# Value products of attention: one key tile in each step, or two in every second step

**Profiler page.** How to read it: one execution, slowest core, us unless ns; L and a number is a source line. 1 busy time by engine, 2 the same in 40 slices (tenths; PEclk the granted TensorE clock), 3 DMA queues, 4 the chain that set the end, 5 groups by cost and what they waited for, 6 DMA issues and landing times. The chain is left out here.

```text
span 2408.8 us, 43163 instructions
## 1 busy us (share of the span) xinstructions
PE 1915.0 (80%) x14227; PEld 824.3 (34%) x14228; DVE 1598.1 (66%) x2055; ACT 1422.9 (59%) x2133; POOL 999.9 (42%) x838
## 2 busy tenths in 40 slices
PE   6937888888888888888888888888872660999990
PEld 3502222222222222222222222222221540777770
DVE  4548888888888888888888888888803670333332
ACT  2215777777777777777777777777771330333330
POOL 2036465564655646556465564655600115000005
PEclk9957999999999999999999999999996665999995
DMA  9845455454554545545455554554407883011106
GB/s 291 265 113 161 128 150 148 146 150 141 150 144 150 150 142 150 147 147 150 141 150 149 150 145 141 150 150 147 133 4 227 278 260 112 29 35 33 35 31 214
DMA packets 345876, 345.49 MB, mean 143 GB/s; under 512 B 29296, under 2 KB 329536, under 8 KB 344944
## 3 DMA queue, kind: packets, MB, share of 16 engines
q1 hardware_dynamic: 330656, 310.79, 43.6%
q10 hardware_dynamic: 10496, 16.78, 2.2%
q0 software_dynamic: 4560, 15.80, 2.0%
HBM read 182.85 MB, written 160.22 MB: 142 GB/s over the span
## 5 line engine op out<-in xcount | busy, mean ns | idle before, releaser
L688 DVE TENSOR_REDUCE a_top<-a_ring 128x2 f32<-128x1024 f32 x1024 | 1245.6, 1225 | 292.8 <-PE a_ring L591 269.1
L646 ACT ACTIVATE a_p<-a_ring 128x1024 f32<-128x1024 f32 x1024 | 1049.7, 1027 | 354.5 <-PE a_ring L579 347.4
L603 PE MATMUL a_o<-a_p,a_v 128*32 128x512 f32 x4096 | 546.4, 605 | 22.8 <-ACT a_p L646 15.7
L591 PE MATMUL a_ring<-a_kl,a_q 48*128 48x512 f16 x2048 | 405.3, 392 | 154.3 <-ACT a_p L646 134.0
L543 POOL TENSOR_TENSOR a_tree<-a_tab 128x1024 f32<-128x1024 f32 x64 | 151.8, 2372 | 688.3 <-ACT a_tab L655 688.3
L545 POOL TENSOR_SCALAR a_tree<-a_tree 128x1024 f32<-128x1024 f32 (+2 forms) x192 | 325.9, 1697 | 16.8
L655 ACT ACTIVATE a_tab<-a_side 128x385 f32<-128x385 f32 x512 | 249.5, 487 | 75.0 <-PE a_side L615 74.9
L579 PE MATMUL a_ring<-a_q,a_kl 54*128 54x512 f16 (+3 forms) x1280 | 237.7, 351 | 7.9 <-DVE a_top L688 7.9
L573 PE MATMUL a_ring<-a_ident,a_bias 128*128 128x128 f32 x1472 | 238.3, 286 | 1.6 <-DVE a_top L688 1.6
L579 PE MATMUL a_ring<-a_q,a_kr 54*128 54x512 f16 (+3 forms) x1152 | 232.5, 348 | 4.7 <-DVE a_top L688 4.6
L573 PEld LDWEIGHTS a_ring<-a_ident,a_bias 128*128 128x128 f32 x1472 | 155.1, 141 | 207.1 <-issue 170.8
(11 more groups left out here) (160 smaller groups left out, 1794.6 us busy)
## 6 DMA issues: line engine op xcount, KB each, us to landing
near_bias<-a_tab SPq DMA_DIRECT2D x256, 383.0 KB, 3.3
a_bias<-near_bias SPq DMA_DIRECT2D x256, 256.0 KB, 2.9
a_bias<-near_bias SPq DMA_DIRECT2D x256, 128.0 KB, 2.9
c_raw<-in_L_ffn_w ACTq DMA_DIRECT2D x16, 1024.0 KB, 7.6
v_blocks<-p_v SPq DMA_DIRECT2D x8, 1024.0 KB, 5.5
a_v<-v_blocks SPq DMA_DIRECT2D x16, 512.0 KB, 7.6
a_q<-q_stack SPq DMA_DIRECT2D x32, 192.0 KB, 4.4
a_kl<-k_stack SPq DMA_DIRECT2D x32, 192.0 KB, 5.2
```

What stands on the lines that cost most here:

```text
L591: mm = pe.matmul(ring[at % 3][:, s], q[i][rows, col:col + P], kl[i][rows, kb * WIN:kb * WIN + WIN], start=True, stop=True)
L603: mm = pe.matmul(o[g0:g0 + 32], v[i][:, s, j], pb[g % 3][:, x, s], start=t == 0, stop=t == T - 1, skip_group_check=True)
L646: act.activation(pb[g % 3][:, x], ring[at % 3][:], ACT.Exp, scale=1.0 / SC).then_inc(exps, 1)
L688: dve.tensor_reduce(top[:, u % 2, :, vt // 2, 2 * (vt % 2) + x], ring[at % 3][:], AX.X, ALU.max).then_inc(taken, 1)
```

**Timings so far.**

- median of 3: 2410.08 us (2408.52 to 2412.10)
- profiled execution, its own time: 2410.74 us
- its span: 2408.8 us
- TensorE (PE) busy: 1915.0 us (80%)
- VectorE (DVE) busy: 1598.1 us (66%)
- ScalarE (ACT) busy: 1422.9 us (59%)
- GpSimd (POOL) busy: 999.9 us (42%)
- products, L603: 546.4 us busy, 4096 instructions of 605 ns
- exponents, L646: 1049.7 us busy, 1024 of 1027 ns
- maxima, L688: 1245.6 us busy, 1024 of 1225 ns
- stretch 1066 to 1770 us, granted TensorE clock: 1.00

**Reference program.**

```python
B, S, E, H, D = 2, 2048, 256, 16, 16
Q, K, V = heads(xn @ Wq + bq), heads(xn @ Wk + bk), heads(xn @ Wv + bv)
scores = einsum('bhid,bhjd->bhij', Q, K) / sqrt(D)
rel_idx = clip(pos[None, :] - pos[:, None] + 128, 0, 256)
scores = scores + einsum('bhid,ijd->bhij', Q, rel_table[rel_idx])
attn = softmax(scores, axis=-1)
ctx = einsum('bhij,bhjd->bhid', attn, V)
x = x + ctx @ Wo + bo
x = x + moe(layernorm(x))          # 8 experts, top 1
```

**Patch.** There are four probability buffers in place of three. Products are issued only in even steps after the first, for the two steps before, one call behind the other; the last two follow the loop. An exponent waits for the products of four steps back, whose buffer it takes over.

```diff
-        pb = [sb(f"a_p{i}", [P, 2, 2, WIN]) for i in range(3)]
+        pb = [sb(f"a_p{i}", [P, 2, 2, WIN]) for i in range(4)]
...
-                            mm = pe.matmul(o[g0:g0 + 32], v[i][:, s, j], pb[g % 3][:, x, s], start=t == 0, stop=t == T - 1, skip_group_check=True)
+                            mm = pe.matmul(o[g0:g0 + 32], v[i][:, s, j], pb[g % 4][:, x, s], start=t == 0, stop=t == T - 1, skip_group_check=True)
...
-                    if main:
+                    if main and main % 2 == 0:
+                        products(g - 2)
                         products(g - 1)
...
+                products(LAST - 2)
                 products(LAST - 1)
...
-                    sem_wait(act, summed, g - 2)
-                    act.activation(pb[g % 3][:, x], ring[at % 3][:], ACT.Exp, scale=1.0 / SC).then_inc(exps, 1)
+                    sem_wait(act, summed, g - 3)
+                    act.activation(pb[g % 4][:, x], ring[at % 3][:], ACT.Exp, scale=1.0 / SC).then_inc(exps, 1)
```

**Estimate beforehand.** The prediction took a loop through three engines in attention as the bound: pairs of steps grow from 5.66 to 5.95 us, 74 us over 256 pairs, plus 26 us of transposes, +100 us, giving 2510 us, range 2450 to 2560.

**Outcome.** Change in run time: +10.4%.

The change makes the kernel slower: 2669.28 us (2643.76 to 2689.93) against 2410.31 us, the medians of four executions each. The ratio is 1.104 (95% interval 1.096 to 1.112) over the fast runs, without the slowest at 2689.93 us. By the medians that is 259 us more, 109 us above the top of the forecast range.

The account below looks back on a forecast made before the run.

Parts of the forecast that it names:

- The loop sets the step: In attention, a loop through three engines from one x=1 exponent to the next, 2.83 us, sets the step.
- The odd step can't give its microsecond back: Attention's odd steps lose 1.00 us of products, but ScalarE's two exponents and table eviction keep them at about 2.25 us.
- The even step grows by 0.87 us for the second set: In attention's even steps a second set of products, back to back, adds an estimated 0.87 us, making 3.70 us.
- Transposes come to lie on the loop: Half-hidden transposes of x=0 scores ahead of even steps, waiting for VectorE, cost about 0.1 us a pair, 26 us.
- The sum of the schedule, +100 us: Over attention's 256 pairs of steps, 0.29 us more each gives 74 us; transposes add 26 us.

**Why the prediction was too low.**

The main cause of the measured outcome is TensorE's clock. Steps without products leave TensorE thinly busy (0.48 and 0.45 us in two microseconds on end), its granted clock falls from 1.00 to 0.50, and the next step with its two sets of products then runs at about half speed: 3.64 us for sixteen instructions that take 1.92 us at full clock. Of the 259 us that the change cost, 131 us came back when the thin steps were filled with matmuls of zeros, which cut the time at the low clock from 367 to 40 us.

Point by point:

- **The loop sets the step: right for the difference.** The prediction said that the x=1 exponent waits for scores that stand behind the products. It took the 2.83 us of that loop for every step before; steps of 2.83 us are the common ones, but the mean was 3.12 us (49.99 us for 16 steps). After the change ScalarE waits 1.74 to 1.96 us there in an even step at full clock, and with one of the two sets left out the even steps shorten by 0.75 to 0.86 us, nearly all that a set takes.
- **The odd step can't give its microsecond back: right.** About 2.25 us were expected of it, bounded by two exponents and a table eviction; at full clock half of the odd steps took 2.20 and the mean was 2.31. The loop lost 1.00 us of products there, and the odd steps became 0.67 us shorter on average (2.98 to 2.31), where the sum had 0.58.
- **The even step grows by 0.87 us for the second set: right.** One set leaves 1.00 us from its start to the scores behind it; two leave 1.86 (1101.03 to 1102.89 us in the trace after). The Trainium skill, "TensorEngine Tiling (Array Packing)", Key Properties, says that changing the tiling mode drains TensorE. The 0.14 us saved by running two sets on end are in keeping with that, though no run here parts it from the filling of the pipeline.
- **Transposes come to lie on the loop: plausible, and the term too small.** The sum had 0.1 us a pair of steps for transposes that the shorter odd step no longer hides. At full clock the even steps grew by 1.05 us on average (3.27 to 4.32), 0.19 more than the second set. The transposes do wait 0.31 us for VectorE at the end of a short odd step (1112.82), but they waited 0.37 us before too, and no run takes them out, so that the 0.19 us are theirs is not shown.
- **The sum of the schedule, +100 us, came out in part by luck.** The steps at full clock give +98. The even steps grew by 0.08 us more than the sum had, the odd steps shrank by 0.09 us more, and the two cancel.
- **The failed step: TensorE's speed was taken as fixed.** The prediction's sum used durations of rows at a granted clock of 1.00 and held no term for a fall. The prediction took 1.00 us of products out of every second step and asked only what ScalarE and VectorE would do there, not how thinly TensorE would be busy. The missing term measured 161 us, with 367 us of attention at 0.50 where it had been 6. It alone carries the time out of the range of 2450 to 2560: without it the same sum ends near 2510.

Some signs could be had beforehand. The granted clock read 1.00 from 1066 to 1770 us and TensorE was busy 88% of that stretch, 619.75 of 704 us. The second step of a unit was already its thinnest, 77% busy, with one microsecond at 0.51. Without its products it came to 50%; that this would be enough for a fall could not be read from the rows.

The Trainium skill, "TensorE: Matmul & The Clock Gate", What's actually happening, says that the throttled state is the default and that activity of the array releases it. The filled kernel agrees in direction: with 1306 more matmuls the low clock in attention shrank from 367 to 40 us. The granted clock has two levels in the traces, 0.50 and 1.00.

**What to carry to other kernels.**

Before moving work of TensorE from one step to another, lay out what is left in the step that loses it, and price the steps behind it at the low clock as a second case: here that case was 161 of the 259 us. Running two sets on end saved 0.14 us a pair, but on a loop through several engines pairing pays only if the step that loses the work shortens by more than the other grows; here one became 0.67 us shorter, for ScalarE was the next limit, and the other 1.05 us longer. When a trace at a changed schedule shows the same instruction slower (605 to 690 ns on average here), read the granted clock before looking for contention.

**What the runs showed of the hardware.**

The clock fell without a long idle stretch. Ahead of the fall at 1139.4 us TensorE was busy 0.48 and 0.45 us in two microseconds, and the longest single wait was 0.98 us; none of the other 66 falls in attention had a longer one just ahead of it. After it TensorE was wholly busy for 6.8 us before the clock was back at 1.00.

A microsecond of low clock cost less than half of one: 161 us for 361 us more at 0.50 than before, about 0.45 each. ScalarE and VectorE did not slow down with TensorE: exponents took 1030 ns (1027 before) and maxima 1223 ns (1225 before). Two executions of the changed kernel agree: one ran 2643.76 us at a mean granted clock of 0.875, another 2669.14 us at 0.866. By an estimate from these figures (twice the time, times what the clock lacks to 1) the second had 54 us more at 0.50, and it took 25 us longer.

Matmuls with all-zero weights over 48 rows, issued in the waits of the thin steps, cut the low clock in attention from 367 to 40 us.
